# Attention maxima turned by four instructions and carried by two transfers, with a new order of some steps

**Trace summary.** The page is one execution under the profiler, slowest core; times in us unless marked ns, Lnnn a source line. Parts: engine busy times, 40 slices in busy tenths (PEclk is TensorE's granted clock), DMA queues, the critical chain, the costliest instruction groups (busy, mean ns, idle before and its releaser), DMA issues.

```text
span 312.3 us, 7023 instructions
## 1 busy us (share of the span) xinstructions
PE 304.8 (98%) x2553; PEld 236.2 (76%) x2553; DVE 225.1 (72%) x796; ACT 124.5 (40%) x190; POOL 137.3 (44%) x134
## 2 busy tenths in 40 slices
PE   7999999999999989999999999998999999999996
PEld 3976888778688777778778777867678768687885
DVE  7885987956796978399897849898676672553544
ACT  4766426024415431623515152545517355732000
POOL 1636294204306362563414133837779213793000
PEclk9999999999999999999999999999999999999999
DMA  7996473206301922082163118127321000220122
GB/s 233 325 275 117 129 118 105 67 3 101 66 3 32 150 62 65 22 170 71 37 103 70 25 52 132 39 69 114 92 71 51 22 4 0 69 67 2 67 103 101
DMA packets 17354, 26.57 MB, mean 85 GB/s; under 512 B 4484, under 2 KB 5092, under 8 KB 17320
## 3 DMA queue, kind: packets, MB, share of 16 engines
q1 hardware_dynamic: 17128, 25.92, 35.6%
q10 hardware_dynamic: 192, 0.20, 0.3%
HBM read 16.86 MB, written 2.10 MB: 61 GB/s over the span
## 4 chain that ended last, share of the span: by engine, by line
PE 84%; DVE 7%; SPq 3%; DMA 3%; issue 1%; ACT 1%; POOL 0%
PE bank L802 31%; PE bank L902 19%; PE bank_pair L673 4%; PE bank_pair L674 4%; PE bank_pair L675 4%; PE bank_pair L870 4%; PE bank_pair L831 2%; DVE bank_pair L1226 2%; PE bank_pair L857 2%; PE bank_pair L706 2%; PE bank_pair L874 2%; PE bank_pair L838 2%; DMA stack<-qsplit 2%; SPq L618 2%; PE bank_pair L854 2%
## 5 line engine op out<-in xcount | busy, mean ns | idle before, releaser
L802 PE MATMUL bank<-xsplit,w 64*128 64x512 f32 x1056 | 138.8, 392 | 0.0
L802 PEld LDWEIGHTS bank<-xsplit,w 64*128 64x128 f32 x1056 | 100.7, 185 | 14.6 <-issue 1.4
L1226 DVE CUSTOM_DVE_ANT_0 bank_pair<-bank_pair,mask 128x256 f32<-128x256 f32 (+1 forms) x256 | 82.8, 395 | 19.0 <-PE bank_pair L831 18.0
L1056 ACT ACTIVATE p<-bank_pair 128x1024 f32<-128x1024 f32 x48 | 48.5, 1028 | 55.8 <-PE bank_pair L854 49.9
L1381 POOL TENSOR_SCALAR_AFFINE_SELECT p<-p 128x512 f32<-128x512 f32 (+1 forms) x48 | 37.7, 789 | 67.0 <-ACT p L1056 66.8
L1317 POOL TENSOR_TENSOR w<-raw,w 128x512 fp32r<-128x512 f32 x22 | 28.3, 1295 | 45.4 <-DVE mturn L1242 27.4
L902 PE MATMUL bank<-w,xsplit 64*128 64x512 f32 x336 | 41.8, 390 | 0.3 <-PE bank L902 0.3
L902 PEld LDWEIGHTS bank<-w,xsplit 64*128 64x128 f32 x336 | 31.9, 185 | 7.1 <-issue 1.5
L1226 DVE DVE_READ_ACCUMULATOR2_ANT rowmax<- 128x1 f32 x256 | 36.9, 144 | 0.0
L1045 ACT ACTIVATE g<-bank 128x512 f32<-128x512 f32 x22 | 13.2, 599 | 42.2 <-PE bank L802 34.6
L902 PE MATMUL bank<-w,wq_s 64*128 64x512 f32 x192 | 24.7, 392 | 0.8 <-DVE g L1210 0.8
(11 more groups left out here) (125 smaller groups left out, 419.4 us busy)
## 6 DMA issues: line engine op xcount, KB each, us to landing
stack<-qsplit SPq DMA_DIRECT2D x48, 128.0 KB, 4.4
raw<-in_w13T SPq DMA_DIRECT2D x22, 256.0 KB, 4.6
raw<-in_w2T SPq DMA_DIRECT2D x11, 256.0 KB, 2.9
g<-in_x SPq DMA_DIRECT2D x8, 256.0 KB, 5.2
stack<-mturn SPq DMA_DIRECT2D x128, 2.0 KB
raw<-in_xT SPq DMA_DIRECT2D x8, 256.0 KB, 2.9
outT<-p SPq DMA_DIRECT2D x7, 256.0 KB, 2.0
raw<-in_wq SPq DMA_DIRECT2D x4, 256.0 KB, 5.1
```

The costliest lines, as they stand in the source:

```text
L802: mm = pe.matmul(bank[2 * half + w][:, :], w13[rows, t % 2, w, w_part, c * P:(c + 1) * P], x_parts(c, half)[m_part][rows], start=not strai ...
L1056: nc.scalar.activation(out, aux_both(step)[:, :, :], ACT.Exp, scale=SCORE_SCALE).then_inc(exp_done, 1)
L1226: last = nc.vector.tensor_tensor_reduce(out=scores, in0=scores, in1=m, scale=1.0, scalar=-3.0e38, op0=ALU.add, op1=ALU.max, accum_out=out)
```

**Timings so far.**

- time, median of 3 runs: 313.54 us (313.23 to 314.09)
- the profiled execution, its own time: 314.0 us
- its span in the profile: 312.3 us
- TensorE matmul busy: 304.8 us, 98%
- DVE busy: 225.1 us, 72%
- GpSimd busy: 137.3 us, 44%
- ScalarE busy: 124.5 us, 40%
- transfers of maxima, 2.0 KB each: 128

**Reference program.**

```python
xn = layernorm(x)                                  # x: 4 x 256 x 512
q = (xn @ wq).reshape(4, 256, 32, 16); k = xn @ wk; v = xn @ wv
probs = softmax(where(causal, einsum("bqhd,bkd->bhqk", q, k) / 4, -inf))
s = einsum("bhqk,bkd->bqhd", probs, v).reshape(4, 256, 512) @ wo
lin = lambda x, w, a, b: x @ w.T + (x @ a.T) @ b.T * 2.0    # rank 16
h = silu(lin(xn, w1, A1, B1)) * lin(xn, w3, A3, B3)         # hidden 1376
return x + s * silu(lin(h, w2, A2, B2))
```

**Change tried.** The turn of the maxima becomes four instructions of 32x32 that write side by side into 32 partitions, so that two transfers of 16 rows by 128 columns take the place of eight of 16 by 32. GpSimd's wait for `m_ready` after the third step of each unit's maxima is taken out. The last eight groups of each half of the down projection get another order, two merges of low-rank terms (`wa`) and one `pv` step get other places.

```diff
-M_DMAS = 8
+M_DMAS = 2
...
-PV_IN = {16: 3}
+PV_IN = {12: 8, 16: 3}
...
-               ... (3, 0): (3, 10) ... (5, 0): (10, 1) ...
+               ... (3, 0): (4, 2) ... (5, 0): (10, 2) ...
...
-                if half == 0 and k == HT - 1 and n >= 2:
-                    group += [("gate", 0, 2 * pair), ("gate", 0, 2 * pair + 1)]
                 groups.append(group)
         last = groups[-8:]
-        groups[-8:] = [last[n] for n in (0, 1, 2, 4, 3, 6, 5, 7)]
+        groups[-8:] = [last[n] for n in (0, 1, 2, 4, 7, 6, 3, 5)]
+        if half == 0:
+            groups[-3] += [("gate", 0, 0), ("gate", 0, 1)]
+            groups[-1] += [("gate", 0, 2), ("gate", 0, 3)]
...
-        mturn = sb("mturn", [P, TURN])
+        mturn = sb("mturn", [TURN, P])
...
-        def m_rows(u, e, n):
+        def m_rows(u, e):
...
-                for n in range(P // TURN):
-                    for e in range(2):
-                        r0 = n * TURN + e * TURN // 2
-                        sp.dma_start(m_rows(u, e, n), mturn[r0:r0 + TURN // 2, :]).then_inc(m_moved, 16)
+                for e in range(2):
+                    sp.dma_start(m_rows(u, e), mturn[e * TURN // 2:(e + 1) * TURN // 2, :]).then_inc(m_moved, 16)
...
-                        nc.vector.transpose(mturn[:], msplit[:].bitcast(F32)).then_inc(m_ready, 1)
+                        for n in range(P // TURN):
+                            block_rows = slice(n * TURN, (n + 1) * TURN)
+                            last = nc.vector.transpose(mturn[:, block_rows], msplit[block_rows, :].bitcast(F32))
+                        last.then_inc(m_ready, 1)
...
-                elif kind == "max":
-                    _, u, k = step
-                    if k == 2:
-
-                        pool.wait_ge(m_ready, u + 1)
```

More of the change, by code:

```diff
@@ L63 @@
 DIRECT = 2
-UP_MERGE_IN = {(1, 0): (0, 8), (1, 1): (0, 10), (2, 0): (2, 1), (2, 1): (2, 7), (3, 0): (3, 10), (3, 1): (6, 1),
-               (4, 0): (7, 7), (4, 1): (8, 8), (5, 0): (10, 1), (5, 1): (10, 12)}
+UP_MERGE_IN = {(1, 0): (0, 8), (1, 1): (0, 10), (2, 0): (2, 1), (2, 1): (2, 7), (3, 0): (4, 2), (3, 1): (6, 1),
+               (4, 0): (7, 7), (4, 1): (8, 8), (5, 0): (10, 2), (5, 1): (10, 12)}
 MAX_AT, MMOVE_AT, PV_AT, EXP_AT = (0, 3, 5), 9, 9, (9, 11, 12)
@@ L523, in by_batch @@
             return cols.rearrange("p (b t q) -> p b t q", t=2, b=2)
-        def m_rows(u, e, n):
+        def m_rows(u, e):
             r0 = e * UPPER + QK_ROWS
-            rows = stack[(u // 2) % 2][r0:r0 + 2].bitcast(F32).rearrange("r j (t b q) -> r (j t) b q", t=2, b=2)
-            return rows[:, :, u % 2, n * TURN:(n + 1) * TURN]
+            return stack[(u // 2) % 2][r0:r0 + 2].bitcast(F32).rearrange("r j (t b q) -> r (j t) b q", t=2, b=2)[:, :, u % 2, :]
         def q_source(k, e, part):
```

**Effect.** Run time went up by 1.6%.

The changed kernel takes 318.41 us (median of 4 runs, 318.12 to 321.83) against 313.81 us for the kernel before in the same runs: a ratio of 1.0159, 95% interval 1.0102 to 1.0217. It is slower by 4.6 us, where 312.4 us was forecast. The profiled execution took 318.37 us with a span of 316.7 us, and the granted clock of TensorE was full in every slice.

A forecast was written before the change was run, and what follows sets the result against it. The prediction took TensorE to bound the kernel, 98% busy. From 313.5 us it took 1.7 us of removed waits and added 0.6 us for one DVE delay: 312.4 us, range 311.2 to 314.0 us.

The forecast's parts named there:

- TensorE bounds the kernel: Whole kernel: TensorE is busy for 98% of the span, so a change shows only where TensorE waits or in new waits.
- A block of 32x32 costs as much as the turn of 128x32: Turn of the maxima on DVE: four turns at 0.21 us each add 0.63 us per unit, 10 us over 16 units.
- Most of it falls into DVE's idle time: DVE, 72% busy, over 90% in several slices: the added 10 us was to fall mostly into its idle time.
- one full delay of 0.6 us: Where DVE is last, the extra turns lengthen TensorE's wait; one full delay, 0.6 us, was charged.
- the start of the down projection: Example of a place where DVE is last: TensorE's existing wait of 0.8 us there was to lengthen.
- The strongest way to the other side: DVE's backlog reaches TensorE, 4 x 0.63 = 2.5 us and contention against 1.7 us: about 314.7 us; slower had chance 0.17.
- 1.1 us at the queries: TensorE's wait for queries carried into stack should go whole, 1.1 us, as six fewer issues free the queue.
- 0.3 us at the merge: TensorE's wait for merged weights: moving the merge from slot 3 to slot 4 should take away 0.3 us.
- 0.3 us at the last groups: Down projection: the new order of the last groups should take away most of TensorE's 0.3 us wait for them.
- Some contention with a GpSimd that no longer pauses: Slower DVE operations beside a GpSimd without its pause, named only in the 314.7 us case, with no size of its own.

**Why the prediction was wrong.**

The main cause: three more turn instructions per unit on DVE, 0.2 us each, delay what stands behind them on DVE, and TensorE waits for that. Shown from both sides: three unused turns added to the kernel before cost 3.9 us (318.27 beside 314.37 us), and the changed kernel with one turn per unit in place of four is back at 313.83 us beside 314.37 us. A second, smaller cause is that GpSimd no longer pauses for the turn of the maxima: with the pause put back the changed kernel took 316.97 us in place of 318.41 us.

Where each part gains and loses can be read by setting the same matmul of two traces side by side. The table gives how much later it began than in the kernel before, in us; the left column is its start in the kernel before (the 241st, 871st, 901st, 1861st, 2041st and last of 2553 matmuls). The first turn comes at 38.2 us there.

| start before | four turns, two transfers | three unused turns | pause out | moved steps | the change | the change with the pause | the change with one turn |
|---|---|---|---|---|---|---|---|
| 37.84 | 0.90 | 2.12 | 0.62 | 0.25 | 0.10 | -0.05 | 4.13 |
| 107.92 | 2.71 | 3.43 | 0.68 | 0.46 | 2.19 | 1.92 | 4.60 |
| 112.27 | 1.41 | 3.11 | -0.65 | 0.45 | 0.88 | 0.62 | 3.29 |
| 220.92 | 3.75 | 4.96 | -0.64 | 0.47 | 3.15 | 2.92 | 3.50 |
| 240.47 | 4.16 | 5.24 | -0.18 | 0.49 | 5.21 | 3.30 | 4.23 |
| 309.23 | 4.20 | 5.22 | -0.16 | -0.36 | 4.39 | 2.47 | 3.39 |

Each column is one execution. The first row is lost before any turn has run, and it differs from trace to trace by up to 4 us; what the parts do is the change from the first row to the last.

- **TensorE bounds the kernel, so only its waits count.** Right as far as it goes; but a list of waits shows only who is late now, not how near the others are. At 49 us the gating came just in time for TensorE, and it was in no list. That place alone cost 0.82 us.
- **A block of 32x32 costs as much as the turn of 128x32, so 0.63 us more per unit, 10 us over all.** Right: a turn took 200 ns where the whole had taken 211 ns, DVE's busy time rose by 9.4 us, and by the starts of the operations around it a unit lost 0.74 us.
- **Most of it falls into DVE's idle time, and one full delay of 0.6 us reaches TensorE.** This is the step that failed. Of some 12 us (16 x 0.74) the turns and transfers alone cost 3.9 us by the medians; in their trace TensorE fell back by 3.3 us from the first row of the table to the last. As 1.3 us regained at the queries are already taken off there, the delays were 4.6 us. In the changed kernel TensorE waited for DVE at many places: for gating at 52 and 109 us, for merges at 139, 153, 211, 225 and 239 us, for the turned output at 199 us. At the one place that the forecast named, the start of the down projection, the wait did not grow but went from 0.80 to 0.57 us. DVE's share of 72% is an average: nine of the 40 slices are at 90% or more, and in the timeline of the kernel before it worked from 204 to 213.8 us without a gap of 0.05 us, through maxima, turn, merges, gating and the output, and TensorE used the merges and the gating right behind.
- **The strongest way to the other side, 314.7 us.** The right mechanism, by banks freed later, but a quarter of the units was too little: it was about half of the 16. It was given as the lesser chance, and the range ended at 314.0 us.
- **1.7 us gained: 1.1 us at the queries, 0.3 us at the merge, 0.3 us at the last groups.** Right in size. Between the second and the third row of the table stands the wait for the queries, and there TensorE regained 1.3 us in every kernel with two transfers or without the pause, and 0.3 us in the one with unused turns and eight transfers. The moved steps alone gave 0.8 us (312.96 beside 313.79 us) and 0.6 us by the table: they took the wait at the merge away, brought one of 0.5 us for the row maxima, and gained 0.4 us at the last groups of each half. Delays for DVE hid all of this in the time.
- **Some contention with a GpSimd that no longer pauses.** It was named beside the rival and stood at nothing in the sum. Without the pause the first operation of the split took 0.34, 0.93 and 1.24 us in three units of the changed kernel, in place of 0.17 us, and the last two were just ahead of a merge that TensorE then waited for by 1.11 and 0.83 us. With the pause put back these waits were 0.36 us and none, and the table has 1.8 us between the two kernels. In the kernel before without its pause the same three units were held up about as long (0.34, 0.89 and 1.24 us), and TensorE fell back by only 0.5 us: with one turn per unit there was room left for most of it.

In the two units DVE's operation began while GpSimd's ran and ended within 0.05 us of its end. The Trainium skill, page "SBUF — State Buffer", section "Who interferes with whom", says that VectorE's `tensor_scalar` can enter a mode that uses the port pair it shares with GpSimd, and that whoever issues first keeps the pair for its whole instruction while the other is blocked. By that rule the operation, if it is in that mode, should wait for GpSimd's end, and the trace agrees (223.05 against 223.03 us); the mode itself is not in the trace.

By the table, in the changed kernel the gains were 1.9 us (1.3 at the queries, 0.6 by the moved steps) where 1.7 us was forecast, the turns cost 4.4 us where 0.6 us was charged (the change with the pause fell back by 2.5 us, with these gains in it; the first column gives 4.6 us), and the missing pause cost 1.8 us where nothing was charged: 4.3 us, as in the column of the change. The sum of the three parts measured alone, by the medians +3.9, -0.8 and -0.3 us, is only +2.8 us against +4.6 us, for two reasons: the wait for the queries is in two of the parts and can be taken away only once (1.3 us), and the operations that GpSimd holds up cost more beside four turns.

With two transfers the turns cost 3.9 us (317.71 beside 313.79 us) and with eight transfers also 3.9 us (318.27 beside 314.37 us). The traces show why the fewer transfers are not seen there: they bring back 1.3 us in place of 0.3 us at the queries, but four turns cost TensorE more at each place than one with three unused ones ahead of it (0.79 and 0.64 us at the first such wait), and the scatter before the first turn is as large as the rest.

**What to carry to other kernels.**

A wait that is absent from the list is not slack: before adding work to an engine that feeds the bounding one, look in the timeline at how long ahead of its use each of its results is ready, place by place, since a busy share of 72% says nothing of it. The distance between a result and its use that is there even where the bounding engine waits for it, 0.14 us here, is no slack. Splitting one instruction that works on 128 partitions into four of 32 took four times as long here (0.84 in place of 0.21 us), and the 1.1 us of one wait that it took away did not pay for that. A pause that looks idle can be what keeps two engines from colliding, and most of what it saves appears only once one of them is late. And when parts measured alone do not add up to the whole, look first for a wait that two of them take away.

**What the runs showed of the hardware.**

A turn of 32x32 took 199 to 203 ns and one of 128x32 took 211 to 213 ns, while one of 128x256 took 446 ns. The number of partitions made next to no difference, and 224 columns more cost 235 ns, about 1 ns each; so an estimate from these numbers is that of the 211 ns some 180 are a fixed cost per instruction. The Trainium skill, page "VectorE: DVE Perf Modes", section "The TRN2 errata — SBUF-src ops pay a fixed extra latency per instruction", says that many small tiles pay this cost each time where a large one pays it once; the trace agrees, with 0.84 us for the four turns and 0.21 us for the one.

A `tensor_scalar` of DVE on 128x16 elements, 0.17 us by itself, took 1.24 us when it began at 235.79 us beside an operation of GpSimd that ran from 235.70 to 236.99 us. Three turns that ran beside another such operation of GpSimd, from 208.80 us on, took 199 to 203 ns each, as all 64 did.
